# Probability-value product in two pieces of 256 queries, one behind each maximum tile of a step

### What is the reference?

```python
qkv = (x @ W_qkv.T + b_qkv).reshape(B, S, 3, H, Hd).transpose(2, 0, 3, 1, 4)
q, k, v = qkv[0], qkv[1], qkv[2]
scores = einsum('bhqd,bhkd->bhqk', q, k) / sqrt(Hd)
bias = -slopes[:, None, None] * abs(pos[None, :] - pos[:, None])
probs = softmax(scores + bias[None], axis=-1)
out = einsum('bhqk,bhkd->bhqd', probs, v).transpose(0, 2, 1, 3).reshape(B, S, D) @ W_out.T + b_out
x = layernorm(x + out)
shared = silu(x @ Ws_up) @ Ws_down
aff = x @ centroids.T
_, idx = top_k(aff + expert_biases, 8)
w = sigmoid(aff taken at idx); w = w / (sum(w) + 1e-08)
routed = sum over experts e of cw[t, e] * (silu(x @ W_up[e]) @ W_down[e])
x = layernorm(x + shared + routed)
```

### What does the change do?

The product with the values becomes two pieces of 256 queries: one stands behind the first tile of a step, where the whole product stood, and one at the end of the step, behind the second tile. The copy of the sums moves to a step later, ahead of that step's exponentials; the transposes go to the end of the step, and their copy behind the exponentials. The reciprocal is taken a step later, and the multiply by it moves from VectorE to GpSimd. Left out of the diff: the load of the query bias rows counts on the same semaphore as the other loads of its buffer, so one wait at the start of a group goes.

```diff
             if p % NQT == 5 and p // NQT + 1 < HALVES:
                 e.append(("max", p // NQT + 1))
             e += [("unit", STEPS * (p // STEPS) * HG + p % STEPS * HG + h) for h in ORDER[:2]]
+            e += [("unit", STEPS * (p // STEPS) * HG + p % STEPS * HG + h) for h in ORDER[2:]]
             if p % NQT == 2 and p >= NQT:
                 e.append(("u", p // NQT - 1))
-            return e + [("unit", STEPS * (p // STEPS) * HG + p % STEPS * HG + h) for h in ORDER[2:]]
+            return e
 
         b_list = [("max", 0)] + [x for p in range(N_STEP) for x in b_step(p)] + [("u", HALVES - 1)]
         b_at = {x: n for n, x in enumerate(b_list)}
...
             u, r = divmod(k, GROUP_TILES // 2)
             return 4 * u + r % 8 // 2, 2 * (r // 8) + r % 2
 
+        def scale_views(n):
+
+            g, u = divmod(n, 2)
+            return (attn[:, g // 4, u, :, (g % 4) * HG * HD:(g % 4 + 1) * HG * HD].rearrange("p t (h c) -> p t h c", h=HG),
+                    u_rows[:, n % 2, :, 0:HD].rearrange("p (t h) c -> p t h c", t=4),
+                    rden[:, n % 2, :, :].rearrange("p (t h) c -> p t h c", t=4).to_broadcast([128, 4, HG, HD]))
+
         def paired(cols, out):
 
             return cols.rearrange("p (g e j) -> p g e j" if out else "p (g j e) -> p g e j", g=H // HG, e=2)
...
                                                u_sb[:, n % 2, 128 * t:128 * t + 128], ident32[:, :])
                 last.then_inc(b_full, 1)
 
-            def p_t_v(p):
+            def p_t_v(p, part):
 
                 i, s = divmod(p, STEPS)
                 qh, kt = divmod(s, NQT)
-                if kt == 0 and p >= NQT:
-                    pe.wait_ge(u_taken, p // NQT)
-                if s in (0, 4):
-                    pe.wait_ge(v_staged, 2 * i + s // 4 + 1)
-                if diag_index(s) is not None:
-                    pe.wait_ge(diag_done, 8 * i + diag_index(s) + 1)
-                else:
-                    pe.wait_ge(b_free, last_unit(p) + 1)
+                if part == 0:
+                    if kt == 0 and p >= NQT:
+                        pe.wait_ge(u_taken, p // NQT)
+                    if s in (0, 4):
+                        pe.wait_ge(v_staged, 2 * i + s // 4 + 1)
+                    if diag_index(s) is not None:
+                        pe.wait_ge(diag_done, 8 * i + diag_index(s) + 1)
+                    else:
+                        pe.wait_ge(b_free, last_unit(p) + 1)
+                cols = slice(256 * part, 256 * part + 256)
                 for h in range(HG):
-                    last = nc.tensor.matmul(accum_u[32 * h:32 * h + 32, :], v_stage[:, kt, h, :],
-                                            probs[:, s % NP_SLOTS, h, :], start=kt == 0, stop=kt == NQT - 1)
-                last.then_inc(pv_done, 1)
+                    last = nc.tensor.matmul(accum_u[32 * h:32 * h + 32, cols], v_stage[:, kt, h, :],
+                                            probs[:, s % NP_SLOTS, h, cols], start=kt == 0 and part == 0,
+                                            stop=kt == NQT - 1, skip_group_check=True)
+                if part == 1:
+                    last.then_inc(pv_done, 1)
 
 
             pe.wait_ge(qk_taken, 2)
...
                     tile_second(t0)
                 scores(p, ORDER[1])
                 if p >= LAG:
-                    p_t_v(p - LAG)
-                if p % NQT == 2 and p >= NQT:
-                    transpose_u(p // NQT - 1)
+                    p_t_v(p - LAG, 0)
                 if tiles:
                     tile_first(t0 + 1)
                 scores(p, ORDER[2])
                 if tiles:
                     tile_second(t0 + 1)
                 scores(p, ORDER[3])
+                if p >= LAG:
+                    p_t_v(p - LAG, 1)
+                if p % NQT == 2 and p >= NQT:
+                    transpose_u(p // NQT - 1)
                 for kind, c in a_step(p):
                     at_or_pr(kind, c)
             for p in range(N_STEP - LAG, N_STEP):
-                p_t_v(p)
+                p_t_v(p, 0)
+                p_t_v(p, 1)
             transpose_u(HALVES - 1)
             pe.wait_ge(b_free, len(b_list))
 
...
                     take_max(p // NQT + 1)
                 if p >= NP_SLOTS:
                     act.wait_ge(pv_done, p - NP_SLOTS + 1)
+                if p % NQT == 2 and p >= NQT:
+                    take_u(p // NQT - 1)
                 exp(p, ORDER[0])
                 exp(p, ORDER[1])
+                exp(p, ORDER[2])
+                exp(p, ORDER[3])
                 if p % NQT == 2 and p >= NQT:
                     take_u_rows(p // NQT - 1)
-                exp(p, ORDER[2])
-                if p % NQT == 1 and p >= NQT:
-                    take_u(p // NQT - 1)
-                exp(p, ORDER[3])
 
             def std_dev(n, tiles):
                 act.wait_ge(var_ready, n + 1)
...
 
             def u_scale(n):
 
-                g, u = divmod(n, 2)
                 dve.wait_ge(recip_done, n + 1)
-                nc.vector.tensor_tensor(
-                    attn[:, g // 4, u, :, (g % 4) * HG * HD:(g % 4 + 1) * HG * HD].rearrange("p t (h c) -> p t h c", h=HG),
-                    u_rows[:, n % 2, :, 0:HD].rearrange("p (t h) c -> p t h c", t=4),
-                    rden[:, n % 2, :, :].rearrange("p (t h) c -> p t h c", t=4).to_broadcast([128, 4, HG, HD]), ALU.mult
-                ).then_inc(attn_done, 1)
+                nc.vector.tensor_tensor(*scale_views(n), ALU.mult).then_inc(attn_done, 1)
 
             def add_rows(c, psum):
 
...
                 n = p // NQT - 1
                 if t0 < TILES:
                     pass_a_tile(t0)
-                if p % NQT == 3 and n >= 0:
+                if p % NQT == 4 and n >= 0:
                     u_recip(n)
                 if t0 < TILES:
                     pass_a_tile(t0 + 1)
-                if p % NQT == 3 and n >= 0:
-                    u_scale(n)
                 for kind, c in a_step(p):
                     at_or_pr(kind, c)
 
...
                             ALU.add).then_inc(res_ready, 1)
                 if p % NQT == 4 and p // NQT + 1 < HALVES:
                     split_max(p // NQT + 1)
+                if p % NQT == 5 and p >= NQT:
+                    n = p // NQT - 1
+                    pool.wait_ge(recip_done, n + 1)
+                    nc.gpsimd.tensor_tensor(*scale_views(n), ALU.mult).then_inc(attn_done, 1)
                 if s == 2 and i:
                     pool.wait_ge(pv_done, STEPS * i)
                     stage_v(i, 1)
```

More of the change, by code:

```diff
@@ L223, in build @@
         v_taken = sem("v_taken")
-        q_bias_in = sem("q_bias_in")
         stacked = [sem(f"stacked{n}") for n in range(3)]
@@ L369, in load_q_bias @@
                     sp.dma_start(q_stack[64 * e:64 * e + ROWS_BIAS, buf, :, :].rearrange("p a s -> p (a s)").bitcast(f32),
-                                 q_bias[:, :]).then_inc(q_bias_in, 16)
+                                 q_bias[:, :]).then_inc(stacked[buf], 16)
             def load_bias(g):
@@ L549, in tile_first @@
                 if k == 0:
-                    pe.wait_ge(stacked[g % 3], 16 * LOADS * (g // 3 + 1))
-                    pe.wait_ge(q_bias_in, 32 * min(g + 1, 3))
+                    pe.wait_ge(stacked[g % 3], 16 * (LOADS * (g // 3 + 1) + 2))
                 if t >= 2:
```

### What does the profiler show before the change?

How to read it: one execution, slowest core, us unless ns; L and a number is a source line. 1 busy time by engine, 2 the same in 40 slices (tenths; PEclk the granted TensorE clock), 3 DMA queues, 4 the chain that set the end, 5 groups by cost and what they waited for, 6 DMA issues and landing times. The chain is left out here.

```text
span 1336.4 us, 21804 instructions
## 1 busy us (share of the span) xinstructions
PE 1222.0 (91%) x6440; PEld 618.1 (46%) x6440; DVE 1066.3 (80%) x1968; ACT 920.4 (69%) x1765; POOL 387.7 (29%) x529
## 2 busy tenths in 40 slices
PE   2459999999999999999999998679999998999995
PEld 1223333333333333333333344547777765777773
DVE  3238898989898898889888965868777778877877
ACT  1135877787777777877777776656666677666665
POOL 2134312331233113311331131433333322333330
PEclk7776999999999999999999999789999999999998
DMA  7824101110211011101210000000000100100011
GB/s 250 196 98 135 41 10 49 49 41 10 49 49 42 9 49 49 47 10 43 49 46 9 5 2 10 6 16 25 25 25 25 29 15 20 29 25 25 25 52 36
DMA packets 47065, 57.47 MB, mean 43 GB/s; under 512 B 13984, under 2 KB 40480, under 8 KB 44064
## 3 DMA queue, kind: packets, MB, share of 16 engines
q1 hardware_dynamic: 46992, 56.55, 15.2%
HBM read 45.52 MB, written 12.85 MB: 44 GB/s over the span
## 5 line engine op out<-in xcount | busy, mean ns | idle before, releaser
L1020 DVE CUSTOM_DVE_ANT_0 junk<-ring_a,corr_add_sb 128x1024 bf16<-128x1024 f32 x512 | 608.3, 1222 | 135.3 <-PE ring_a L540 132.3
L869 ACT ACTIVATE probs<-ring_c 128x512 f32<-128x512 f32 x1024 | 537.3, 604 | 153.7 <-PE ring_c L597 152.9
L597 PE MATMUL ring_c<-q_stack,k_stack 58*128 58x512 f32 x1024 | 404.4, 466 | 0.7 <-ACT probs L869 0.7
L540 PE MATMUL ring_a<-k_stack,q_stack 56*128 56x512 f32 x1024 | 349.3, 447 | 36.7 <-DMA q_stack<-q_bias 28.0
L540 PEld LDWEIGHTS ring_a<-k_stack,q_stack 56*128 56x128 f32 x1024 | 159.0, 189 | 293.8 <-DVE row_max L1020 228.3
L632 PE MATMUL ring_c<-probs,v_stage 128*32 128x512 f32 x2048 | 274.3, 608 | 1.3 <-POOL probs L1291 1.3
L952 ACT ACTIVATE hid<-ring_c 128x512 f32<-128x512 f32 x264 | 158.0, 598 | 131.3 <-PE ring_c L750 131.3
L1179 DVE TENSOR_TENSOR hid_w<-ring_c,hid 128x512 f32<-128x512 f32 x256 | 177.1, 692 | 87.8 <-ACT hid L952 83.3
L1291 POOL TENSOR_TENSOR probs<-probs,corr_mul_sb 128x512 f32<-128x512 f32 x128 | 164.5, 1285 | 223.3 <-ACT probs L869 203.6
L597 PEld LDWEIGHTS ring_c<-q_stack,k_stack 58*128 58x128 f32 x1024 | 168.6, 185 | 87.1 <-ACT probs L869 83.2
L1184 DVE TENSOR_TENSOR hid_lo<-hid_w,hid_hi 128x512 fp32r<-128x512 f32 x264 | 182.1, 690 | 0.1
(11 more groups left out here) (122 smaller groups left out, 915.6 us busy)
## 6 DMA issues: line engine op xcount, KB each, us to landing
k_stack<-k_bias SPq DMA_DIRECT2D x32, 256.0 KB
w_raw<-in_w_pairs SPq DMA_DIRECT2D x64, 128.0 KB, 2.0
k_stack<-k_parts SPq DMA_DIRECT2D x96, 64.0 KB
q_parts<-x SPq DMA_DIRECT2D x16, 256.0 KB, 3.2
k_parts<-x SPq DMA_DIRECT2D x8, 512.0 KB, 5.2
corr_add_sb<-in_corr_add SPq DMA_DIRECT2D x32, 128.0 KB, 3.5
q_stack<-q_parts SPq DMA_DIRECT2D x32, 128.0 KB
probs<-in_x_t SPq DMA_DIRECT2D x4, 512.0 KB, 5.0
```

What stands on the lines that cost most here:

```text
L540: return nc.tensor.matmul(ring_a[:, t % 2, 512 * half:512 * half + 512], q_stack[r:r + ROWS_A, g % 3, qt // 4, at + 128 * (qt % 4):at + 12 ...
L597: nc.tensor.matmul(psum, k_stack[r:r + ROWS_B, i % 3, h // 2, 128 * kt:128 * kt + 128], q_stack[r:r + ROWS_B, i % 3, qh, 512 * (h // 2):51 ...
L869: nc.scalar.activation(probs[:, p % NP_SLOTS, h, :], ring_c[:, entry % 3, :], ACT.Exp).then_inc(b_free, 1)
L1020: nc.vector.tensor_tensor_reduce(out=junk[:, t % 2, :], in0=ring_a[:, t % 2, :], in1=corr_add[:, h, 896 - 128 * qt:896 - 128 * qt + S], sc ...
```

### What were the times without the change?

| What | Value |
|---|---|
| time, median of 3 runs | 1337.66 us (1337.65 to 1340.04) |
| profiled execution: its own time, and its span | 1338.2 us, 1336.4 us |
| busy over the span | TensorE 1222.0 us, VectorE 1066.3, ScalarE 920.4, GpSimd 387.7 |
| busy from 80 to 780 us, attention | TensorE 686.35 us of 700, VectorE 616.99, ScalarE 537.35, GpSimd 200.78 |
| granted TensorE clock there | 0.98 |
| maximum on VectorE, line 1020, 512 times | 1222 ns each, 135.3 us idle ahead of it, 132.3 of that for TensorE's tile |
| exponential on ScalarE, line 869, 1024 times | 604 ns each, 153.7 us idle ahead of it, 152.9 of that for TensorE's score |
| multiply by the reciprocals on VectorE, line 1044, 300 to 700 us | 19 times, 775 ns each |
| transposes of the sums, line 615, one group of four | 0.66 us |

### What did the forecast say?

TensorE's order of work was taken to bound the attention step, VectorE close behind. Eight steps at 19.8 + 0.9 = 20.7 us against 22.02 us, over 30.5 periods, gain about 41 us: forecast 1296 us, from 1274 to 1324 us.

### Did it help?

Run time went down by 3.0%.

The changed kernel takes 1297.16 us (median of 4 runs, 1296.72 to 1300.16) against 1337.97 us for the kernel before in the same comparison. The ratio is 0.9699, with a 95% interval of 0.9683 to 0.9716: about 41 us faster.

What follows compares the result with a forecast made beforehand.

Steps and rivals of the forecast that it cites:

- The wait: Attention stage, second score of a step: it starts 0.27 us behind its tile until its bank is read; this would go.
- TensorE's order of work: Attention stage: claimed to set the step, with VectorE close behind at 1.15 us a tile, 2.30 us a step.
- A half step: TensorE, attention stage: 0.34 us to the second pair, about 0.35 us to the product, 0.55 us for a 256-query piece.
- for starting twice: TensorE's 256-query piece: a little added to half of the product's 0.99 us, giving an estimated 0.55 us.
- the move of the multiply: Attention stage: the multiply leaving VectorE comes once in eight steps, and GpSimd has room; no time was given.
- the 0.9 us for the transposes and the wait around them: Attention stage, once in eight steps: an estimated 0.9 us added to the steps' 19.8 us.
- Eight steps: Attention stage: 19.8 us plus 0.9 us, 20.7 us in all against 22.02 us before.
- The product 1.3 x 30.5: Whole attention stage: gain of 1.3 us per eight steps times 30.5 such periods (244 steps with tiles), about 41 us.
- The feared side: TensorE's pieces: at 0.75 us each the step would be 2.8 us, the kernel near 1385 us; chance of slower 0.09.

### Why was the prediction right?

The prediction was 1296 us and the kernel takes 1297.16 us. The main cause of the 41 us: the product with the values, 0.99 us long, closed a loop from TensorE through ScalarE's exponential and back, 2.61 us long, and putting half of the product behind each pair of scores opened that loop, so that a plain step takes 2.46 us.

- **The wait was the right one.** The prediction took from TensorE's timeline that one score in each step came 0.27 us behind its tile, because its bank had still to be read, and said that this wait would go. It went: the two start together at 419.95 us in the changed kernel's trace. What makes it the cause is the pair of kernels with exponentials of half length (384 instead of 604 ns): with the product whole this shortened the time to 1291.74 us, 0.9637 of before, and cut the same wait to 0.04 us with no change to the order of work; with the alternated pieces it brought only some 5 us more, and the plain step stayed at 2.45 us. The prediction called the step of before set by TensorE's order of work. That was not the whole of it: the same order ran 47 us faster once the exponential was shorter, so it was the loop through the exponential that set the step.
- **The alternation, not the size of the pieces.** With both pieces side by side in the old place the kernel took 1347.7 us, and with one whole product 1347.55 us, the rest of the change being the same. By the ratios, 1.0061 and 0.9699 of before, placing the pieces apart is worth (1.0061 - 0.9699) x 1338 = 48 us.
- **The terms of the sum.** A half step was put at 0.34 + 0.35 + 0.55 = 1.24 us; measured were 0.34 + 0.33 + 0.57 = 1.24 us. In the 0.55 us the prediction had added a little to half the product "for starting twice". The runs show when that is paid: two pieces in one place cost 1.00 us, no more than the whole, and two pieces apart 2 x 0.57 us, 0.14 us more. Between them TensorE goes over from the tiles, which use two groups of rows, to the product, which uses four groups of columns, twice in a step instead of once. The Trainium skill's page "TensorEngine Tiling (Array Packing)" says under "Key Properties" that a change of tiling mode drains TensorE; the 0.14 us are in keeping with that, but no run here tells such a drain from the first weights of a block or another cost of its start.
- **What the sum passed over.** It counted nothing for the move of the multiply, which it called once in eight steps. But the sum holds only with the multiply off VectorE: with it back there the changed kernel took 1308.29 us, 0.9754 of before instead of 0.9699, some 7 us more. The later copy of the sums had no term of its own and falls under the 0.9 us for the transposes and the wait around them. It can cost more than that: where the product is whole, the later copy and transposes made the kernel about 8 us slower than before (1.0061), as TensorE waits 14.1 us for the copy; in the changed kernel this wait is 6.0 us.
- **What agrees by luck.** Eight steps were put at 20.7 us and took 20.75 us, but as two small misses that cancel: 8 x 2.46 = 19.7 us for the steps instead of 19.8 us, and 1.07 us for the transposes and the wait instead of 0.9 us. The kernel before took 22.18 us for eight steps in the mean of 27 such periods, not the 22.02 us of the stretch that was read, and the first 48 maxima, three periods, took 96.0 us in both kernels and gained nothing. The product 1.3 x 30.5 is 39.7, not 41. So the mechanism and its size were right; that the time came out to within 1.2 us is luck.
- **The feared side did not come.** The prediction's way to a slower kernel was a piece that does not shorten with its columns, at 0.75 us. It measured 0.57 us.

What stays open: shorter exponentials still bring some 5 us in the changed kernel (4.6 us by the medians, 6 us by the ratios). The wait for the copy of the sums, 6.0 us in all, is gone there; how much of the 5 us is owed to that was not tried.

### What carries over to other kernels?

When an engine that works in program order has one long block in its step and a neighbour is idle for part of each step, look for a loop, not for the busiest engine: here ScalarE was idle for 152.9 us, waiting for scores, and still the length of one of its instructions set the step. Splitting the long block and spreading the parts between the producers of the neighbour's work opens the loop; what it costs, 0.14 us a step here, is measured by running the parts side by side. An operation that is off the path before may be on it afterwards: the place of the multiply made no difference that showed with the whole product (1350.2 us with it on VectorE, 1347.55 us on GpSimd), and was worth some 7 us once the steps were shorter.

### What did the runs show of the hardware?

Two float32 multiplies of the same shape on VectorE, both with two inputs in SBUF, the on-chip memory, took 0.29 us and 1.05 us; the slow one began while GpSimd was at work on data in SBUF and ended 0.15 us after it. They came by turns in that kernel, and in the kernel before too, at 0.29 and 1.21 us, so that its mean of 775 ns is the time of neither. The maximum, which reads one of its inputs from TensorE's result banks and one from SBUF, took 1.22 us beside GpSimd as without it. The Trainium skill's page "SBUF — State Buffer" says under "Who interferes with whom" that VectorE and GpSimd share a pair of ports as an exclusive lock, that a VectorE instruction with two inputs in SBUF contends with a GpSimd instruction that reads SBUF, and that one with at most one such input does not; the multiplies and the maximum agree with it. The same multiply took 0.41 us on GpSimd.
